# A two-layer decoder on one core: new orders of the second layer's pieces on five engines, and thirty constant products on TensorE

## The chip, the cores and the metric

The kernel runs on one core of a Trainium2 chip. The metric is the device time of one execution in microseconds, taken as the median of a few runs. Times inside the execution are us from the first instruction of the profiled one.

## The reference

`x` is [4, 256, 256]: four samples of 256 tokens with 256 features. Two layers follow each other, each with an attention, an attention to a context `ctx_512` [4, 256, 64] and a feed-forward part, every part in the form `x = x + f(layernorm(x))`. The change lies in the second layer:

```python
x = x + _L1_attn_ref(_layernorm(x, axis=-1), L1_attn_w_qkv, L1_attn_b_qkv, L1_attn_w_out, L1_attn_b_out)
x = x + _L1_xattn_ref(_layernorm(x, axis=-1), ctx_512, L1_xattn_Wq, L1_xattn_Wkv_expand, L1_xattn_Wout)
x = x + _L1_ffn_ref(_layernorm(x, axis=-1), L1_ffn_gate_weight, L1_ffn_w_gate, L1_ffn_w_up, L1_ffn_w_down)
```

The first has 16 heads of 16 features. The second has 16 heads whose queries come from `x` and whose keys and values come from the context, with a causal mask. The third is a mixture of 28 experts of width 176: a softmax of 28 gate values for each token picks the six largest, each token goes through its six experts (`silu(x @ wg) * (x @ wu) @ wd`), and the results are added with the normalized gate values as weights.

## The kernel before, in words

The program is written for each engine by hand. `plan()` (L160) lays down the sequence of pieces. For the second layer it reads `ORDERS` (L44), five strings, one for each engine: PE (TensorE), DVE (VectorE), ACT (ScalarE), POOL (GpSimd) and SP (the DMA queue). A name such as `xe_t.0.1@6` is a piece with its arguments, and after the @ the PSUM bank into which TensorE writes. Each engine runs its own string strictly in that order. Within the pieces semaphores say when data is there: a piece waits for what it reads and for its bank to be free, and all that stands behind it on its engine waits with it.

The pieces of a sample b of the second layer, in the order of their dependence:

- Self attention. `l1_tr` transposes normalized tokens, `a_mm.b.0..2` makes q, k and v (four products of 128x256 in each piece; a product of f32 operands has two records in the trace, so x8). They are written to memory by `a_wr` and read back in another layout by `a_rd` (both on SP), v is transposed by `vtr.b.0` and `vtr.b.1`. Then sixteen units i, four for each sample: `us.i` scores (products with only 32 rows), its maximum on VectorE and exponentials on ScalarE, `un.i` sums on VectorE and the scaling on GpSimd (L2555), `ut.i` transposes and their copies, `upv.i` for two units the products with v. `a_out` brings the result to memory and back, and `ao_m.b` is the output product and the addition to `x`.
- Attention to the context. `xp_stat`, `xp_xh`, `xp_tr` and `xp_q` make the queries, `x_kv` the keys and values, `xs.i`, `xt.i` and `xpv.i` are scores, transposes and products for 32 units, `xe_t.b.0`, `xe_t.b.1`, `xe_o` and `xe_m` finish the sample.
- Routing. `rt_stat.b` takes mean and variance on VectorE and then the power -0.5 of two columns on GpSimd (L2502). `rt_xh` (VectorE, L1986) scales the rows, `rt_tr` transposes them, `rt_g` makes the gate values, `rt_k` picks six experts, `rk` counts with a triangular product, and `rt_p` computes a place for each copy of a token (L2040). `sc.b.0` to `sc.b.3` on GpSimd are three indirect DMAs each (L2566), twelve for a sample, 48 in all, that scatter the rows to the experts' places in memory. `rt_xh.b` waits for the scatters of sample b - 2.

The experts begin when all 48 scatters have landed (`ldx(0)` on SP waits for the four semaphores `xg0` to `xg3`). They read blocks of 128 rows, and add their results to memory with indirect DMAs.

A constant product is one call of `mm` in `warm(t, n)` (L780): identb (128x128, bf16) times negm (128x512, bf16) into a bank whose contents are not read. The kernel has some of them already, among them ten before `l1_tr.0`, four as `w.0.4`, and eleven before the experts. `room(u)` (L776) waits until the bank of u is free.

Of the kernel before, what the change touches and what calls it, by code (L numbers as in the profile page):

```python
# [33 lines left out]
def blocks_of(p):  # L34
# [27 lines left out]
    "DVE": (  # L62
# [24 lines left out]
    "POOL": (  # L87
# [72 lines left out]
def plan():  # L160
    p = Plan()
# [174 lines left out]
def program(nc, D):  # L336
    ctx = ExitStack()
    with ctx:
        P = plan()
# [424 lines left out]
        def _(e):  # L764
# [735 lines left out]
            for name, args, only in P.seq:  # L1500
                if name in mine and only in (None, "PE"):
                    mine[name](*args)
# [1213 lines left out]
```

## Time and profile before

| | us |
|---|---|
| median of 3 runs | 805.77 |
| lowest and highest | 803.81, 811.96 |
| profiled execution, its own time | 799.24 |
| its span, first to last instruction | 797.3 |
| TensorE busy (share of the span) | 695.9 (87%) |
| VectorE, ScalarE, GpSimd busy | 475.7, 324.9, 306.4 |
| mean granted TensorE clock | 0.946 |

The profiled execution has 1.9 us outside its span, and it is 6.5 us shorter than the median of the runs. TensorE's granted clock is told as a share of full speed: 1.0 is 2.4 GHz and 0.5 is 1.2 GHz. In the timeline the second layer lies between about 301 and 592.

### The profile page before, as it was taken

The numbers are of one execution on the slowest core, as the hardware profiler recorded it, in microseconds if no ns is written. First come the engines' busy times: TensorE is split into PE (matmuls) and PEld (weight loads), VectorE is DVE, ScalarE is ACT, GpSimd is POOL, SyncE is SP. The second block draws the span as 40 slices with busy tenths as digits, with TensorE's granted clock in tenths as the row PEclk, the third lists the DMA queues.
The fourth block names the chain that finished last, engine by engine and source line by source line (L and its number), as shares of the span: only waits on it lengthen the run. The fifth ranks groups of instructions, "written<-read, shape, count | busy, mean of one in ns | idle before, by whom it ended". The sixth has DMA issues, their size and how long they took to land.

```text
span 797.3 us, 14703 instructions
## 1 busy us (share of the span) xinstructions
PE 695.9 (87%) x4777; PEld 499.0 (63%) x4777; DVE 475.7 (60%) x1369; ACT 324.9 (41%) x982; POOL 306.4 (38%) x290
## 2 busy tenths in 40 slices
PE   7899999999878998898998999997339999999990
PEld 5767777767634675677765776775216666666650
DVE  2566668888767727536673757565404555555564
ACT  2464645656411611445546467773102222222210
POOL 3053435445410003123220312326644666666661
PEclk9999999999999999979999799999569999999995
DMA  8999999000242014613000006312945777777768
GB/s 326 279 349 350 350 347 374 5 1 12 96 167 97 1 38 153 175 40 101 33 15 14 1 28 256 148 51 77 380 166 111 138 136 138 132 131 135 139 84 234
DMA packets 83607, 115.79 MB, mean 145 GB/s; under 512 B 7036, under 2 KB 74829, under 8 KB 82510
## 3 DMA queue, kind: packets, MB, share of 16 engines
q1 hardware_dynamic: 69708, 97.96, 37.9%
q0 software_dynamic: 13104, 16.52, 12.5%
q8 instruction: 40, 0.66, 0.3%
q10 hardware_dynamic: 722, 0.38, 0.2%
q14 instruction: 33, 0.27, 0.1%
HBM read 58.21 MB, written 56.63 MB: 144 GB/s over the span
## 4 chain that ended last, share of the span: by engine, by line
PE 37%; issue 5%; POOL 4%; DMA 3%; DVE 2%; ACT 2%; SPq 1%; DVEq 0%; POOLq 0%; ACTq 0%
PE PS L766 29%; PE PS L774 8%; POOL xg L2566 3%; POOL y L2582 1%; DMA y<-fwd,xh 1%; DMA yb<-y 1%; DVE R L1887 1%; ACT R L2354 1%; DMA y<-fwd,xT 0%; SPq L750 0%; ACT R L2136 0%; ACT R L2408 0%; DVE R L1940 0%; DMA xg<-xr,pos 0%; DVE R L1894 0%
## 5 line engine op out<-in xcount | busy, mean ns | idle before, releaser
L766 PE MATMUL PS<-R 32*128 32x128 f32 (+11 forms) x1196 | 151.0, 373 | 13.4 <-DVE R L2015 3.3
L766 PE MATMUL PS<-W_all,fgu 128*128 x450 | 128.1, 434 | 2.2 <-DVE fgu L2088 2.0
L766 PEld LDWEIGHTS PS<-R 32*128 32x128 f32 (+5 forms) x1196 | 93.1, 189 | 50.3 <-issue 29.3
L766 PEld LDWEIGHTS PS<-W_all,fgu 128*128 128x128 f32 x450 | 82.5, 190 | 36.4 <-issue 3.2
L2136 ACT ACTIVATE R<-PS 128x512 f32<-128x512 f32 (+5 forms) x164 | 79.9, 540 | 47.8 <-PE PS L774 35.0
L774 PE MATMUL PS<-ident,R 128*128 128x128 f32 x600 | 88.3, 287 | 9.9 <-POOL R L2555 3.9
L2582 POOL DMA_INDIRECT y<-fwd,xh x45 | 70.1, 1557 | 55.3 <-DVE fwd L2102 48.0
L774 PEld LDWEIGHTS PS<-ident,R 128*128 128x128 f32 x600 | 68.7, 148 | 34.2 <-issue 19.2
L2555 POOL TENSOR_TENSOR R<-R 128x1024 f32<-128x1024 f32 x16 | 30.3, 1900 | 100.3 <-DVE R L1896 100.3
L2502 POOL TENSOR_TENSOR rs<-rs,mh 128x1 f32<-128x1 f32 x48 | 26.9, 562 | 105.7 <-DVE rs L1524 105.4
L2512 POOL TENSOR_TENSOR R<-R 128x512 f32<-128x512 f32 x44 | 44.9, 1042 | 56.8 <-DVE R L1623 56.8
L2136 ACT ACTIVATE fgu<-PS 128x512 f32<-128x512 f32 (+1 forms) x38 | 22.5, 591 | 100.7 <-PE PS L774 98.6
L2582 POOL DMA_INDIRECT y<-fwd,xT x30 | 46.7, 1557 | 21.8 <-DVE fwd L2102 16.3
L1608 DVE TENSOR_REDUCE R<-PS 128x2 f32<-128x512 f32 x64 | 41.1, 684 | 20.8 <-PE PS L766 20.5
L2218 ACT ACTIVATE R<-PS,R 128x256 f32<-128x256 f32 x88 | 40.4, 473 | 28.9 <-DVE R L1615 28.9
L766 PE MATMUL PS<-negm,identb 128*128 128x512 bf16 (+1 forms) x164 | 38.1, 350 | 15.3 <-POOL fwd L2574 12.0
L2102 DVE TENSOR_SCALAR fwd<-PS,fwd 128x256 f32<-128x256 f32 x75 | 36.3, 484 | 23.4 <-PE PS L766 17.1
L2463 ACT ACTIVATE fwd<-PS 128x176 f32<-128x176 f32 x75 | 23.8, 317 | 57.4 <-PE PS L766 57.4
L766 PE MATMUL PS<-xT,fgu 48*128 48x256 f32 (+1 forms) x194 | 44.0, 431 | 1.0 <-ACT xT L2136 0.7
L2354 ACT ACTIVATE R<-PS,R 128x128 f32<-128x128 f32 x128 | 34.6, 396 | 16.8 <-DVE R L1887 16.7
L2077 DVE TENSOR_TENSOR fwd<-PS,fwd 128x176 f32<-128x176 f32 x38 | 13.0, 341 | 40.2 <-ACT fwd L2463 40.0
L766 PEld LDWEIGHTS PS<-xT,fgu 48*128 48x128 f32 (+1 forms) x194 | 28.1, 202 | 14.1 <-issue 8.8
(290 smaller groups left out, 1369.3 us busy)
## 6 DMA issues: line engine op xcount, KB each, us to landing
xg<-zrow SPq DMA_DIRECT2D x28, 1088.0 KB, 12.2
W_all<-in_wgu SPq DMA_DIRECT2D x2, 3360.0 KB, 16.0
W_all<-in_wgu SPq DMA_DIRECT2D x1, 6720.0 KB, 25.3
xh<-xg SPq DMA_DIRECT2D x45, 136.0 KB, 2.7
R<-in_wqkv SPq DMA_DIRECT2D x1, 4096.0 KB, 18.2
xT<-xg SPq DMA_DIRECT2D x30, 136.0 KB, 2.9
y<-zrow SPq DMA_DIRECT2D x3, 1152.0 KB, 11.7
scrq<-bqkv SPq DMA_DIRECT2D x12, 256.0 KB, 2.8
```

The costliest lines, as they stand in the source:

```text
L766: return e.matmul(out, l, r, start=start, stop=stop, skip_group_check=True)
L774: return e.transpose(out, a, ident[:, :] if idt is None else idt)
L1608: own.mark(e.tensor_reduce(mx[s][:, :, hh], us[hh].t[:, :].rearrange("p (q k) -> p q k", q=2), X, ALU.max))
L2102: e.tensor_scalar(ys[j % 3], u.t[:, 0:256], w[:, 6:7], None, ALU.mult).then_inc(u.free, 1)
L2136: return e.activation(out, a, ACT.Copy)
L2218: a = e.activation(Pr[2 * (j % 3) + hh][:, qc, :], us[hh].t[:, qc * 256:qc * 256 + 256], ACT.Exp, bias=nb[s][:, qc, hh:hh + 1], scale=SA, ...
L2354: a = e.activation(Pu[m][:, g, :], us[jj].t[:, r * 128:r * 128 + 128], ACT.Exp, bias=mxx[m][:, g:g + 1], scale=1.0)
L2502: e.tensor_tensor(v[1], v[0], mh[:, 0:1], ALU.pow).then_inc(sem("rstd"), 1)
L2512: e.tensor_tensor(p, p, rc[j % 2][:, :, hh:hh + 1].to_broadcast([128, 2, 256]), ALU.mult).then_inc(sem("norm"), 1)
L2555: e.tensor_tensor(Pu[m], Pu[m], rcu[m].rearrange("p (g o) -> p g o", o=1).to_broadcast([128, 8, 128]), ALU.mult).then_inc(sem("un"), 1)
L2566: e.indirect_dma_start(out=D["xg"][:, :], out_offset=bass.IndirectOffsetOnAxis(ap=posi[b % 2][:, i:i + 1], axis=0), in_=xr[:, i // 6, :], ...
L2582: e.indirect_dma_start(out=D[f"y{y}"][:, :], out_offset=bass.IndirectOffsetOnAxis(ap=xb[j % NX][:, 268:269].bitcast(I32), axis=0), in_=ys[ ...
```

## The change

All five strings are partly put into another order. No piece is added or left out in them. On GpSimd `rt_stat.1` stood behind `sc.0.0` and stands behind all twelve scatters of sample 0; `rt_stat.2` stood behind `sc.1.0` and now stands ahead of it; `rt_stat.3` stood behind `sc.2.1` and stands behind all twelve scatters of sample 2; `xp_stat.0` moves ahead of `un.8`. On SP `a_wr.1.1` goes before `a_rd.0.1`. On TensorE, VectorE and ScalarE the moves are swaps of near neighbours. On TensorE these are, among some twelve, `vtr.0.0` before `a_mm.2.2`, `x_kv.0.1` before `ut.1`, `ut.7` before `us.9` and `rt_g.0` before `xp_q.2.1`, and on ScalarE `xt.3` before `xs.4`.

A piece of TensorE can now carry a number behind a %, and the program then issues that many constant products before it, into the bank of the piece, after waiting for that bank. Seven pieces have one: `vtr.0.1` 3, `ut.5` 4, `vtr.3.0` 6, `vtr.3.1` 5, `xe_t.0.0` 3, `xt.31` 5, `xe_t.3.0` 4, thirty products in all.

```diff
--- before.py
+++ after.py
     "PE": (
...
-        "a_mm.1.1@7 a_mm.1.2@6 l1_tr.4@7 l1_tr.5@7 l1_tr.6@6 a_mm.2.0@7 a_mm.2.1@6 us.0 us.1 us.2 a_mm.2.2@7 "
-        "vtr.0.0@6 vtr.0.1@7 ut.0 vtr.1.0@6 vtr.1.1@7 ut.1 us.3 x_kv.0.1@6 x_kv.0.2@6 upv.1 ut.2 us.4 "
...
-        "x_kv.1.0@6 x_kv.1.1@7 upv.5 ut.6 ao_m.0@7 us.8 us.9 ut.7 vtr.3.0@7 upv.7 vtr.3.1@6 us.10 xp_tr.0@6 "
...
+        "a_mm.1.1@7 a_mm.1.2@6 l1_tr.4@7 l1_tr.5@7 l1_tr.6@6 a_mm.2.0@7 a_mm.2.1@6 us.0 us.1 us.2 vtr.0.0@6 "
+        "a_mm.2.2@7 vtr.0.1@7%3 ut.0 vtr.1.0@6 vtr.1.1@7 x_kv.0.1@6 ut.1 us.3 x_kv.0.2@6 upv.1 ut.2 us.4 "
+        "l1_tr.7@7 us.5 a_mm.3.0@7 a_mm.3.1@6 ut.3 a_mm.3.2@7 upv.3 vtr.2.0@7 us.6 ut.4 vtr.2.1@6 us.7 ut.5%4 "
+        "x_kv.1.0@6 x_kv.1.1@7 upv.5 ut.6 ao_m.0@7 us.8 ut.7 us.9 vtr.3.0@7%6 upv.7 vtr.3.1@6%5 us.10 "
...
+        "xt.5 xt.6 xt.7 xpv.5 xp_tr.1@7 us.12 xpv.7 us.13 us.14 xe_t.0.0@6%3 xe_t.0.1@6 ao_m.2@6 ut.12 "
...
+        "xt.30 rt_tr.2@6 xt.31%5 rt_g.2@7 xpv.31 xe_t.3.0@6%4 xe_t.3.1@7 rk.2@6 xe_o.3@7 xe_m.3@7 rt_tr.3@6 "
+        "rt_g.3@7 rk.3@6 "),
...
     "ACT": (
...
-        "xs.2 xs.3 xt.2 xs.4 xt.3 xt.4 xs.5 xs.6 xs.7 xt.5 x_kv.2.0 xt.6 xt.7 x_kv.2.1 us.12 xp_tr.1 us.13 "
+        "xs.2 xs.3 xt.2 xt.3 xs.4 xt.4 xs.5 xs.6 xs.7 xt.5 x_kv.2.0 xt.6 xt.7 x_kv.2.1 us.12 us.13 xp_tr.1 "
...
     "POOL": (
-        "l1_stat.2.4 l1_stat.4.6 l1_stat.6.8 l1_init un.0 un.1 un.2 un.3 un.4 un.5 un.6 un.7 un.8 xp_stat.0 "
-        "un.9 un.10 xp_stat.1 un.11 un.12 un.13 xp_stat.2 un.14 rt_stat.0 un.15 xp_stat.3 sc.0.0 rt_stat.1 "
-        "sc.0.1 sc.0.2 sc.0.3 sc.1.0 rt_stat.2 sc.1.1 sc.1.2 sc.1.3 sc.2.0 sc.2.1 rt_stat.3 sc.2.2 sc.2.3 "
+        "l1_stat.2.4 l1_stat.4.6 l1_stat.6.8 l1_init un.0 un.1 un.2 un.3 un.4 un.5 un.6 un.7 xp_stat.0 un.8 "
+        "un.9 un.10 xp_stat.1 un.11 un.12 un.13 xp_stat.2 un.14 rt_stat.0 un.15 xp_stat.3 sc.0.0 sc.0.1 "
+        "sc.0.2 sc.0.3 rt_stat.1 rt_stat.2 sc.1.0 sc.1.1 sc.1.2 sc.1.3 sc.2.0 sc.2.1 sc.2.2 sc.2.3 rt_stat.3 "
         "sc.3.0 sc.3.1 sc.3.2 sc.3.3 "),
     "SP": (
-        "a_wr.0.0 a_wr.0.1 a_wr.0.2 a_rd.0.0 a_wr.1.0 a_rd.0.1 a_rd.0.2 ld_m4 a_rd.1.0 a_wr.1.1 a_wr.1.2 "
+        "a_wr.0.0 a_wr.0.1 a_wr.0.2 a_rd.0.0 a_wr.1.0 a_wr.1.1 a_rd.0.1 a_rd.0.2 a_wr.1.2 a_rd.1.0 ld_m4 "
         "a_rd.1.1 a_wr.2.0 a_rd.1.2 a_wr.2.1 a_wr.2.2 a_rd.2.0 a_rd.2.1 a_rd.2.2 a_out.0 a_wr.3.0 a_wr.3.1 "
-        "a_rd.3.0 a_rd.3.1 a_wr.3.2 a_rd.3.2 a_out.1 a_out.2 a_out.3 ld_w.0 ld_w.1 "),
+        "a_wr.3.2 a_rd.3.0 a_rd.3.1 a_rd.3.2 a_out.1 a_out.2 a_out.3 ld_w.0 ld_w.1 "),
 }
...
     def __init__(self):
         self.seq, self.fills = [], {}
         self.k, self.f = [0] * 8, [0] * 8
-        self.items, self.slot = [], {}
+        self.items, self.slot, self.warm = [], {}, {}
 
     def add(self, name, *args, banks=(), told=True, only=None):
         self.seq.append((name, args, only))
...
     for engine, order in ORDERS.items():
         pieces[engine] = []
         for piece in order.split():
+            piece, _, n = piece.partition("%")
             piece, _, bank = piece.partition("@")
             name, *args = piece.split(".")
+            if n:
+                p.warm[(name, *(int(a) for a in args))] = int(n)
             pieces[engine].append((name, [int(a) for a in args], [int(b) for b in bank]))
     p.items = [(name[0], args[0]) for name, args, _ in pieces["PE"] if name in ("us", "xs")]
     p.slot = {v: k for k, v in enumerate(p.items)}
...
                     "mp": mp, "et": et, "eu": eu, "eh": eh, "ed": ed, "w": w}
             for name, args, only in P.seq:
                 if name in mine and only in (None, "PE"):
+                    if (name, *args) in P.warm:
+                        u = fill(name, *args)
+                        room(u)
+                        warm(u.t[:, :], P.warm[(name, *args)])
                     mine[name](*args)
```

## Rows read from the trace of the kernel before

**Rows 1.** The page: busy tenths and clock in 40 slices of 19.9 us.
```profile
PE   7899999999878998898998999997339999999990
...
POOL 3053435445410003123220312326644666666661
PEclk9999999999999999979999799999569999999995
```

**Rows 2.** The chain that ended last, 560 to 595: start, us, what.
```profile
562.12 0.58 POOL rs L2502
...
573.70 0.96 POOL xg L2566
...
587.61 2.43 DMA xg<-xr,pos
...
592.52 2.21 DMA xh<-xg
```

**Rows 3.** Timeline of GpSimd, 509 to 575: start, us, instruction, idle before.
```profile
509.38 0.57 POOL L2502 TENSOR_TENSOR rs<-rs,mh 128x1 f32<-128x1 f32 x1 [13.27 <-DVE rs L1524]
...
540.38 0.57 POOL L2502 TENSOR_TENSOR rs<-rs,mh 128x1 f32<-128x1 f32 x1 [8.90 <-DVE rs L1524]
...
541.86 1.04 POOL L2566 DMA_INDIRECT xg<-xr,pos  x1 [0.20 <-issue]
...
552.20 0.96 POOL L2566 DMA_INDIRECT xg<-xr,pos  x1 [0.30 <-issue]
554.81 0.96 POOL L2566 DMA_INDIRECT xg<-R  x1 [1.66 <-DVE R L2040]
...
562.12 1.12 POOL L2502 TENSOR_TENSOR rs<-rs,mh 128x1 f32<-128x1 f32 x2
...
573.70 0.96 POOL L2566 DMA_INDIRECT xg<-xr,pos  x1 [2.95 <-DVE pos L2040]
```

**Rows 4.** Timeline of VectorE, 554 to 560, same columns.
```profile
554.36 0.17 DVE L2040 CAST R<-R 128x12 int32<-128x12 f32 x1
...
559.98 0.15 DVE L1524 TENSOR_SCALAR rs<-mv 128x1 f32<-128x1 f32 x1
```

**Rows 5.** 323 to 541: us; busy PE, PEld, DVE, ACT, POOL; clock; DMA share, GB/s.
```profile
323.00:541.00 218.00, 201.83 (x1686) 153.35 (x1684) 131.43 (x277) 128.03 (x377) 52.15 (x44) 0.93 0.22 74
```

**Rows 6.** Timeline of TensorE, constant products and three waits.
```profile
301.09 2.33 PE L766 MATMUL PS<-negm,identb 128*128 128x512 bf16 x10
...
337.32 2.95 PE L774 MATMUL PS<-ident,R 128*128 128x128 f32 x24 [2.57 <-POOL R L2555]
...
377.20 1.09 PE L774 MATMUL PS<-ident,R 128*128 128x128 f32 x8 [1.36 <-POOL R L2555]
...
424.12 0.40 PE L766 MATMUL PS<-R 128*17 128x256 f32 x2 [1.67 <-ACT SelT L2136]
...
588.89 3.89 PE L766 MATMUL PS<-negm,identb 128*128 128x512 bf16 x11 [11.96 <-POOL fwd L2574]
```

**Rows 7.** Timeline of TensorE, the same kinds of work at either clock.
```profile
354.10 6.40 PE L766 MATMUL PS<-xT,fgu 128*128 128x256 f32 x16
...
367.35 1.54 PE L774 MATMUL PS<-ident,R 128*128 128x128 f32 x12
...
383.32 2.74 PE L774 MATMUL PS<-ident,R 128*128 128x128 f32 x12
...
394.07 3.62 PE L766 MATMUL PS<-xT,xq 128*128 128x256 f32 x16
...
445.13 3.54 PE L766 MATMUL PS<-fgu,bqkv 128*128 128x256 f32 x8 [0.92 <-DVE fwd L1963]
...
504.90 1.99 PE L766 MATMUL PS<-fgu,fwd 128*128 128x256 f32 x8 [0.32 <-ACT fwd L2136]
```

**Rows 8.** Clock in single microseconds, same columns as group 5.
```profile
384.00:385.00 1.00, 1.00 (x6) 1.00 (x5) 1.00 (x2) 1.00 (x5) 0.00 (x0) 0.50 0.00 0
...
387.00:388.00 1.00, 1.00 (x30) 0.80 (x23) 0.97 (x1) 1.00 (x6) 0.00 (x0) 1.00 0.05 16
```

51 rows, old and new, of the table ORDERS are left out of this document.

## The prediction

> **What bounds the kernel now.** I read the page's slices first [rows 1]: TensorE is at 8 or 9 tenths nearly everywhere, except in the 29th and 30th slice (558 to 598), where it shows 3 tenths and GpSimd 6 or 7. So the second layer has two parts: a long one held by TensorE, and an end held by something else. The chain that ended last names it [rows 2]: `rt_stat.3` on GpSimd (L2502) at 562.12, the first scatter of sample 3 (L2566) at 573.70, the last one at 587.61, its landing, and the first block of the experts. GpSimd's timeline shows how it came there [rows 3]. `rt_stat.2` waited 8.90 us and ran at 540.38, nine scatters of sample 1 ran from 541.86 to 553.2, six of sample 2 began at 554.81, `rt_stat.3` ran at 562.12, the last six of sample 2 followed, and after 2.95 us of waiting for its places came sample 3. VectorE had the second variance of `rt_stat.3` at 559.98 + 0.15 = 560.13 [rows 4], so GpSimd's queue had already cost it 2 us. From 323 to 541 the bound is TensorE: 201.83 us busy of 218, so 16.2 us without work, at a mean clock of 0.93 [rows 5]. If the clock is at 1.0 or 0.5, a mean of 0.93 is 0.14 of the stretch, 30.5 us, at the lower level, and running at the upper one would shorten it by at most half of that, 15 us.
>
> **The order of GpSimd, the largest term.** A scatter occupies GpSimd's queue for (587.61 - 573.70) / 11 = 1.265 us [rows 2]. Now `rt_stat.2` stands ahead of all twelve scatters of sample 1 and waits for the same variance as before, so nothing of sample 1 is issued before 541.86. The change gives away three scatters that used to run in that wait. Then: twelve of sample 1 from 541.86 to 541.86 + 12 x 1.265 = 557.0; twelve of sample 2 up to 572.2, since their places are there at 554.36 + 0.17 = 554.53 [rows 4]; and only then `rt_stat.3`. In the trace six scatters from 554.81 are followed by it after 7.31 us, 0.28 us less than six times 1.265 [rows 3], so it begins at about 572.0 instead of 562.12, 9.9 us later: nine scatters more in front of it (three given away, six of sample 2), 11.4 us, less the 1.7 us that GpSimd used to wait at 554.81, with 0.2 of rounding between the two sums. What hangs on it goes one after another: rows scaled on VectorE, transposes, copy, gate products, the choice, the count, the places. That took 573.70 - 562.12 = 11.58 us, in a stretch where TensorE's clock is mostly at half already [rows 1], and I see no reason for it to change. Sample 3 then has its twelve scatters still to issue. So the end of the scatters moves by +9.9 us, and with it the experts, which wait for all 48. Bounds: nothing below 7.6 (the six scatters of sample 2 alone, if the three given away were caught up elsewhere), nothing above 11.4 (no idle time won back). `rt_stat.1` behind all of sample 0 costs nothing by the same sum: GpSimd stood idle for 13.27 us ahead of it, until its variance came [rows 3], and nine more scatters there fill 9 x 1.265 = 11.4 us of that. `xp_stat.0` ahead of `un.8` puts two powers, 1.12 us by the row of `rt_stat.3`, in front of the scaling of one unit, and `us.10`, `xp_tr.0` and `x_kv.1.2` stand in front of its `ut.8` on TensorE and hide that.
>
> The Trainium skill (DMA: Bandwidth & Descriptors, the anatomy of a DMA on the GpSimd path) would speak against this term: dispatch takes some 50 ns there, generation of descriptors is small, and most of the fixed 2 us is completion, which doesn't hold the queue. By it nine scatters would delay `rt_stat.3` by an estimated 0.5 us and the term would vanish. The rows have 1.265 us of the queue for each, so I go by them.
>
> **The constant products.** Ten take 2.33 us at full clock, 0.23 each, and eleven take 3.89 us at half, 0.35 each [rows 6]. Nine of the thirty (before `xt.31` and `xe_t.3.0`, 2.1 us) come behind `xe_m.2`; there TensorE is up to 10 us ahead of GpSimd once `rt_stat.3` waits in its queue, so they are free, and without that cover they would cost 2.1. Of the other 21, three before `vtr.0.1` lie ahead of the wait of 2.57 us for `un.0`, and four before `ut.5` ahead of the wait of 1.36 us for `un.6` [rows 6]: free. Fourteen are left (`vtr.3.0`, `vtr.3.1`, `xe_t.0.0`), 14 x 0.23 = 3.3 us. Some lie in short waits for evictions: I take 2.3, bounds 0 and 4.9 (all at half clock).
>
> What they can give back is clock. Sixteen products of `a_mm.3` took 6.40 us at half clock against 3.62 for sixteen like them at full, 2.8 more; twelve transposes at 383.32 took 2.74 against 1.54, 1.2 more; `ao_m.2` took 3.54 against 1.99, 1.55 more [rows 7]. These three are 5.5 us. The products stand beside the second and third, and the spreading of `x_kv.0.1` and `x_kv.0.2` between score units, whose products use 32 rows, may help the first. I take 1.2 + 1.55 + half of 2.8 = 4.15, bounds 0 and 5.5 (and 15 for everything, which nothing in the change reaches).
>
> Here too a page has a rule: the Trainium skill (TensorE: Matmul & The Clock Gate, PE-mode transpose) says that transposes don't count as busy for the clock. That would make the products next to `vtr` and `xe_t` worth more than I give them. In the trace the clock was 0.50 at 384 and 1.00 at 387 with only transposes between 383.3 and 386.1 [rows 7, 8], so the trace doesn't agree.
>
> **The other orders.** ScalarE's `xt.3` before `xs.4` goes at the wait of 1.67 us of `xpv.3` for a copy [rows 6]: I take 1.2, since the exponentials of `xs.4` move back. `vtr.0.0` ahead of `a_mm.2.2` puts four transposes in front of the products on whose eviction `un.0` waits on VectorE, and `ut.0` with it: 4/12 of 1.54 or of 2.74 us [rows 7], 0.5 to 0.9, taken as -0.6. On SP `a_wr.1.1` waits for ScalarE before `a_rd.0.1`, so the k of sample 0 is read later by about one projection piece (1.99 us for one like it, [rows 7]), while TensorE does `a_mm.1.2`, `l1_tr` and `a_mm.2`, which cover it, and which would be its price with no cover; behind it `a_rd.0.2` and `ld_m4` are covered the same way, up to the start of `us.0`. Some ten more swaps, each with one instruction's or one copy's length at stake, get at 14.5 us of other waits (16.2 less 1.67): I take 0.5 in all, bounds -2 and +3. Sum of this part: 1.2 - 0.6 + 0.5 = +1.1.
>
> **Sum.** Until `rt_stat.2` the layer gains -2.3 + 4.15 + 1.1 = 2.95, so 3 us; bounds -4 (no clock, products at 3.3, swaps bad) and +8. The end loses 9.9. The net is +6.9. Against the profiled execution: 799.24 + 6.9 = 806.1. That execution is 6.5 us below the median, which I take for the spread of the runs and keep as an offset: 805.77 + 6.9 = **812.7**. A measurement of this kernel tells about 1% (8 us) from no change, as its own three runs are 8 us apart.
>
> **The rivals.**
> - Not slower, even faster: the long part gains more than the end loses. The place is 323 to 541, the price is what waits and clock hold, 16.2 + 15 us at most; it decides from 9.9 us of gain on. For it: the two are large, and 21 products and most swaps stand there. Against: the named waits and slow pieces are only 1.67, 2.57, 1.36 and 5.5. With 13 us the time would be 805.77 + 9.9 - 13 = 802.7. Chance 0.08.
> - Slower by over 1%: the products hold nothing (their clock falls in other places than they stand, such as among the score units) and are paid in full, and the swaps lose 1 us: gain -3, so 818.7. For it: none of the products stands among the score units. Chance 0.2.
> - Transposes don't count for the clock, contrary to 384 to 387: then the long transposing stretches ran slow for want of other work, and the products win all 5.5 and 1.5 more: gain 6, so 809.7. Chance 0.12. The page on TensorE named above states this rule.
> - The scatters don't hold the queue while they stand in a row, so that the end doesn't move, and the gain of 3 stays: 802.8. Against it: every row of L2566. Chance 0.05. It is what the page on DMA named above would give.
> - My forecast has the remaining 0.55; its own range is 809 to 816.
>
> **The numbers.** The range reaches from 804 to 819: below lie nearly all of the first and fourth case (0.13 less a little), above some of the second (0.1). Slower by over 1% is above 813.8: the second case nearly whole (0.19), a third of the forecast (0.18) and a little of the third, 0.4 in all. Faster by over 1% is below 797.7: 0.05 out of the first and fourth. Within 1%: 0.55.
>
> **What would show it.** In the profile after, GpSimd has 24 scatters in one row from some 539 to 569 and then `rt_stat.3`; no scatter of sample 1 before `rt_stat.2`; the time from L2502 to the first scatter of sample 3 stays 11.6 us, and from there to the experts stays as it is. `rt_stat.2` itself shows the gain of the long part: 540.38 before, 537.4 by my sum. The clock in 323 to 541 should be above 0.93, and the row of `ao_m.2` near 2 us. The prediction is wrong if `rt_stat.2` moves by much more than 3 us either way, or if sample 2 is not behind sample 1 without a pause.

## The result, and the profile after

| | us |
|---|---|
| before, median of 6 runs (lowest, highest) | 803.87 (799.47, 811.96) |
| after, median of 6 runs (lowest, highest) | 817.48 (813.94, 822.8) |
| ratio after to before, 95% interval | 1.0199 (1.0167 to 1.0231) |
| profiled execution after: own time, span, clock | 813.94, 812.1, 0.934 |

The change makes the kernel 2% slower, 13.6 us between the medians and 16 by the ratio, where 6.9 were forecast. The ratio leaves out before's execution of 811.96, which is over 1.5% above its fastest. The profiled execution of after is the shortest of its six. Other executions show granted clocks down to 0.922.

In the page of after, three rows answer to [rows 1]. A slice is now 20.3 us.

```profile
PE   8999999999888988899998999995239999999990
...
POOL 3043435454410003221310405117353666666662
PEclk9999999999989999998898899998559999999995
```

TensorE still stands at 8 or 9 tenths up to a hole of two or three slices. GpSimd has a hole of its own now, the 1 1 in its 26th and 27th slice, 507 to 548, where it had 3 and 2 tenths before.

GpSimd's timeline answers to [rows 3]. In after L2502 has become L2510 and L2566 has become L2574. Between the rows shown at 545.88 and 561.14 stand eleven more scatters, between 561.14 and 575.05 ten, and between 587.62 and 601.61 ten, all 1.26 or 1.27 us apart but for the first two of samples 1 and 3 (1.35 and 1.34).

```profile
509.88 0.96 POOL L2574 DMA_INDIRECT xg<-R  x1 [0.30 <-issue]
513.44 0.57 POOL L2510 TENSOR_TENSOR rs<-rs,mh 128x1 f32<-128x1 f32 x1 [2.60 <-DVE rs L1532]
...
544.38 0.55 POOL L2510 TENSOR_TENSOR rs<-rs,mh 128x1 f32<-128x1 f32 x1 [29.65 <-DVE rs L1532]
545.12 0.55 POOL L2510 TENSOR_TENSOR rs<-rs,mh 128x1 f32<-128x1 f32 x1 [0.19 <-DVE rs L1532]
545.88 1.04 POOL L2574 DMA_INDIRECT xg<-xr,pos  x1 [0.21 <-issue]
...
561.14 0.96 POOL L2574 DMA_INDIRECT xg<-R  x1 [0.30 <-issue]
...
575.05 0.96 POOL L2574 DMA_INDIRECT xg<-R  x1 [0.30 <-issue]
576.04 1.12 POOL L2510 TENSOR_TENSOR rs<-rs,mh 128x1 f32<-128x1 f32 x2
587.62 1.04 POOL L2574 DMA_INDIRECT xg<-xr,pos  x1 [10.46 <-DVE pos L2048]
...
601.61 0.96 POOL L2574 DMA_INDIRECT xg<-xr,pos  x1 [0.30 <-issue]
```

Read from the top: `rt_stat.1` waits 2.60 us where it waited 13.27 [rows 3], since nine more scatters fill that wait. Then GpSimd stands idle for 29.65 us in front of `rt_stat.2`, though three scatters of sample 1 ran in that time before; this is its hole on the page. Behind it come 24 scatters in a row, 0.30 us apart, and `rt_stat.3` starts at 576.04, 31.66 us after `rt_stat.2`. Before, it was 562.12 - 540.38 = 21.74 [rows 3]. From `rt_stat.3` to the first scatter of sample 3 it is 11.58 us in both.

The chain that ended last, 570 to 602, answers to [rows 2]:

```profile
575.05 0.96 POOL xg L2574
576.04 0.58 POOL rs L2510
576.72 0.42 DVE xr L1994
577.27 1.10 PE PS L778 x4
578.40 0.61 ACT xT L2144
579.05 1.92 PE PS L770 x8
...
587.62 1.04 POOL xg L2574
...
601.61 2.43 DMA xg<-xr,pos
```

The chain goes back through `rt_stat.3` into the last scatter of sample 2, so `rt_stat.3` is held by the queue: VectorE had its second variance at 564.57 + 0.15, 11 us before.

```profile
564.57 0.15 DVE L1532 TENSOR_SCALAR rs<-mv 128x1 f32<-128x1 f32 x1
```

The windows show the long part (as [rows 5], and then from the ten constant products ahead of `l1_tr.0` to `rt_stat.2`):

```profile
323.00:541.00 218.00, 204.29 (x1674) 153.35 (x1674) 129.10 (x269) 125.52 (x372) 48.78 (x40) 0.94 0.22 76
303.00:544.00 241.00, 223.10 (x1775) 166.53 (x1773) 144.96 (x317) 132.01 (x387) 55.43 (x56) 0.94 0.23 79
```

The first row is to be held beside [rows 5]. The clock is 0.94 for 0.93, and TensorE is busy 2.5 us longer in the same 218 us (204.29 for 201.83), but that is no gain: `rt_stat.2` comes 241.6 us after the start of the layer (544.38 - 302.79) for 239.3 before (540.38 - 301.09). So the 14.8 us between the two spans are: 1.7 up to the start of the second layer, in unchanged code; 2.3 up to `rt_stat.2`; 9.9 between `rt_stat.2` and `rt_stat.3`; 0.1 up to the last scatter; and 0.8 in the experts, unchanged code again.

### The profile page after: what moved, and what is told of

Read it like the earlier page. It is cut to its first block, busy times and chain, and to the rows that moved or that the text cites. A ratio compares the mean times of both kernels' runs of the same rounds, so it can differ in the third digit from the quotient of the medians.

```text
span 812.1 us, 14763 instructions
## 1 busy us (share of the span) xinstructions
PE 709.5 (87%) x4807; PEld 504.3 (62%) x4807; DVE 476.0 (59%) x1369; ACT 324.6 (40%) x982; POOL 306.3 (38%) x290
## 4 chain that ended last, share of the span: by engine, by line
PE 66%; DVE 13%; issue 10%; POOL 4%; DMA 3%; ACT 3%; SPq 1%; POOLq 0%; PEldq 0%; DVEq 0%; ACTq 0%; PEld 0%
PE PS L770 53%; PE PS L778 13%; POOL xg L2574 3%; DVE R L1616 2%; DVE st L1523 1%; DMA x<-in_x 1%; DMA yb<-y 1%; DMA y<-fwd,xh 1%; ACT R L2226 1%; DVE mv L1525 1%; ACT xT L2144 1%; POOL R L2563 0%; DVE rs L1532 0%; DVE R L1902 0%; SPq L754 0%
## 5 line engine op out<-in xcount | busy, mean ns | idle before, releaser
L770 PEld LDWEIGHTS PS<-W_all,fgu 128*128 128x128 f32 x450 | 83.2, 192 | 37.5 <-issue 4.8
L2510 POOL TENSOR_TENSOR rs<-rs,mh 128x1 f32<-128x1 f32 x48 | 27.0, 564 | 125.4 <-DVE rs L1532 125.1
L770 PE MATMUL PS<-negm,identb 128*128 128x512 bf16 (+1 forms) x194 | 49.9, 381 | 14.6 <-POOL fwd L2582 12.0
L2590 POOL DMA_INDIRECT y<-fwd,xT x30 | 46.7, 1557 | 21.8 <-DVE fwd L2110 16.3
L770 PEld LDWEIGHTS PS<-negm,identb 128*128 128x128 bf16 x194 | 18.1, 104 | 38.5 <-issue 24.0
L770 PE MATMUL PS<-xT,fgu 48*128 48x256 f32 (+1 forms) x194 | 40.4, 409 | 1.5 <-DVE bqkv L1881 0.8
L2144 ACT ACTIVATE xT<-PS 128x256 f32<-128x256 f32 (+1 forms) x32 | 13.4, 441 | 69.5 <-PE PS L778 69.3
## 6 DMA issues: line engine op xcount, KB each, us to landing
R<-in_wqkv SPq DMA_DIRECT2D x1, 4096.0 KB, 18.1
```

Source lines behind the costliest of these rows:

```text
L770: return e.matmul(out, l, r, start=start, stop=stop, skip_group_check=True)
L2144: return e.activation(out, a, ACT.Copy)
L2510: e.tensor_tensor(v[1], v[0], mh[:, 0:1], ALU.pow).then_inc(sem("rstd"), 1)
L2590: e.indirect_dma_start(out=D[f"y{y}"][:, :], out_offset=bass.IndirectOffsetOnAxis(ap=xb[j % NX][:, 268:269].bitcast(I32), axis=0), in_=ys[ ...
```

## The experiments

Each row below is one profiled execution, and the ratio is that of the timed runs. "Long part" is the distance from the ten constant products ahead of `l1_tr.0` to the first power of `rt_stat.2`, "end" from there to `rt_stat.3`. "Half clock" is how much of the long part TensorE's granted clock was at the lower level: the sum of (1 - clock) / 0.5 over windows of 1 us. In e13, e14 and e15 the first of the ten records is missing; 0.23 us is added for it.

| kernel | long part | end | half clock | ratio to before, 95% |
|---|---|---|---|---|
| before | 239.3 | 21.7 | 30.7 | 1 |
| after | 241.6 | 31.7 | 27.3 | 1.0199 (1.0167 to 1.0231) |
| e1 before, GpSimd's powers as after | 239.2 | 31.8 | 30.7 | 1.0173 (1.0133 to 1.0213) |
| e2 after, GpSimd's powers as before | 248.8 | 22.3 | 44.3 | 1.0105 (1.0079 to 1.0130) |
| e3 after, no constant products | 249.7 | 31.7 | 51.2 | 1.0214 (1.0179 to 1.0250) |
| e4 before, all thirty products | 244.5 | 22.6 | 37.5 | 1.0089 (1.0060 to 1.0119) |
| e5 before, eleven products | 245.8 | 21.7 | 51.2 | 1.0102 (1.0081 to 1.0123) |
| e6 as e2, without those eleven | 248.8 | 22.3 | 51.2 | 1.0055 (1.0025 to 1.0085) |
| e7 before, `xt.3` swap | 236.1 | 21.7 | 27.3 | 0.9965 (0.9937 to 0.9993) |
| e8 before, `ut.7` swap | 245.8 | 21.7 | 47.7 | 1.0049 (1.0019 to 1.0078) |
| e9 before, early swaps | 246.1 | 21.7 | 51.2 | 1.0016 (0.9983 to 1.0048) |
| e10 as e7, seven products | 242.4 | 22.4 | 41.0 | 0.9971 (0.9939 to 1.0003) |
| e11 as e7, `rt_stat.3` earlier | 235.9 | 19.0 | 27.3 | 0.9945 (0.9905 to 0.9985) |
| e12 as e6, `ut.7` back | 245.8 | 22.2 | 54.6 | 1.0028 (0.9993 to 1.0062) |
| e13 as e7, three products | 245.0 | 22.4 | 47.8 | 1.0016 (0.9983 to 1.0050) |
| e14 as e7, late swaps | 236.9 | 22.2 | 27.3 | 1.0013 (0.9984 to 1.0043) |
| e15 as e7, eleven products | 242.1 | 21.7 | 41.0 | 0.9991 (0.9966 to 1.0017) |

**How far one profile can be trusted here.** Kernels e7 and e13 issue the same instructions on TensorE until behind `us.14`. Their windows from 340 to 400 (columns as in [rows 5]), e7 first:

```profile
340.00:400.00 60.00, 55.43 (x425) 45.92 (x425) 34.59 (x52) 30.05 (x91) 16.94 (x11) 0.89 0.19 58
```

```profile
340.00:400.00 60.00, 55.46 (x394) 44.35 (x394) 32.35 (x50) 26.44 (x80) 15.63 (x11) 0.76 0.19 58
```

The same code had a clock of 0.89 in one and 0.76 in the other, and counted from the maximum of `us.0` on VectorE the maximum of `us.11` came 6.3 us later. So the length of the long part in one profile says little below 6 us. Two things can be used. One is the distance between the maxima of two neighbouring units on VectorE, where all kernels with an edit agree against all kernels without it. The other is the ratio of the timed runs.

**e1 and e2, the order of GpSimd.** e1 is the kernel before with only these moves; e2 is the kernel after with only these undone:

```diff
-        "un.9 un.10 xp_stat.1 un.11 un.12 un.13 xp_stat.2 un.14 rt_stat.0 un.15 xp_stat.3 sc.0.0 rt_stat.1 "
-        "sc.0.1 sc.0.2 sc.0.3 sc.1.0 rt_stat.2 sc.1.1 sc.1.2 sc.1.3 sc.2.0 sc.2.1 rt_stat.3 sc.2.2 sc.2.3 "
+        "un.9 un.10 xp_stat.1 un.11 un.12 un.13 xp_stat.2 un.14 rt_stat.0 un.15 xp_stat.3 sc.0.0 sc.0.1 "
+        "sc.0.2 sc.0.3 rt_stat.1 rt_stat.2 sc.1.0 sc.1.1 sc.1.2 sc.1.3 sc.2.0 sc.2.1 sc.2.2 sc.2.3 rt_stat.3 "
```

> The kernel before with only the three rt_stat pieces moved on GpSimd, as the change has them. Theory A (each scatter holds GpSimd's queue for 1.265 us, and rt_stat.3 stands behind nine more of them): rt_stat.3 begins 31.7 us after rt_stat.2 instead of 21.7, the time is 9.9 us above before, ratio about 1.012. Rival B (the queue is not held, the end of the change is late for another reason): ratio 1.000.

> The changed kernel with the three rt_stat pieces of GpSimd back in their old places. Theory A: 9.9 us below the changed kernel, so what is left against before is the long part alone: +2 to +4 us, ratio 1.003 to 1.005. If the products and swaps gain as I forecast and the one profile after was a slow one by its clock: -3 us, ratio 0.996. Rival B: no different from the changed kernel, ratio 1.017 to 1.020.

GpSimd's timeline of e1:

```profile
542.74 0.55 POOL L2502 TENSOR_TENSOR rs<-rs,mh 128x1 f32<-128x1 f32 x1 [29.70 <-DVE rs L1524]
...
573.55 0.96 POOL L2566 DMA_INDIRECT xg<-R  x1 [0.30 <-issue]
574.53 1.13 POOL L2502 TENSOR_TENSOR rs<-rs,mh 128x1 f32<-128x1 f32 x2
586.11 1.04 POOL L2566 DMA_INDIRECT xg<-xr,pos  x1 [10.46 <-DVE pos L2040]
```

The long part is that of before to 0.1 us (239.2 for 239.3), and so is every unit in it to 0.2 us. The end is 31.79 us for 21.74, 10.0 more, and the 11.58 behind it are the same. That is the term of 9.9 alone, and Rival B is out. The ratio of 1.0173 is 13.9 us of 803.9, and 9.9 us are 1.0123, a little under its interval; the other 4 are not in the stretch that the edit touches (in e1's profile the second layer itself starts 2.5 us later, behind unchanged code), and their cause stays open. e2 has nearly the end of before again and still costs 1.0105, 8.4 us, more than the 1.003 to 1.005 expected: the long part does not gain 3 us, it loses. Between e2 and after the same moves make 7.6 us, less than the 9.4 of their rows.

**e3 and e4, the constant products.** e3 is after with every number behind a % taken away; e4 is before with all seven numbers added:

```diff
-vtr.0.1@7%3  ut.5%4  vtr.3.0@7%6  vtr.3.1@6%5  xe_t.0.0@6%3  xt.31%5  xe_t.3.0@6%4
+vtr.0.1@7    ut.5    vtr.3.0@7    vtr.3.1@6    xe_t.0.0@6    xt.31    xe_t.3.0@6
```

> The changed kernel without its thirty constant products, all orders kept. Theory C (the products are paid for nearly in full and return no clock): 2 to 4 us below the changed kernel, so +10 to +12 against before, ratio 1.013 to 1.015. Theory D (the products hold the clock, and it is the swaps that cost): equal to the changed kernel or up to 4 us above it, ratio 1.018 to 1.024.

> The kernel before, all its orders kept, with the thirty products in front of the same seven pieces. Theory C (they are paid and return nothing): +2 to +4 us, ratio 1.003 to 1.005, with more half clock between 323 and 541 than they save. Theory D (they hold the clock): -2 to -4 us, ratio 0.995 to 0.998.

e3 against after is within the intervals (1.0214, 1.0199): on the new orders the thirty neither pay nor cost anything that can be told. By the two intervals anything from 5 us gained to 3 us lost is left (an estimate), so e3 alone would also fit its Theory D, that they hold the clock. e4 speaks against it: they cost 1.0089 on the orders of before, above even the 1.003 to 1.005 of the theory that they are paid for. Every unit of e4 stands where it stood in before to 0.2 us up to `us.10`, so the seven ahead of `vtr.0.1` and `ut.5` are free, as said. Its mean clock over all runs is 0.931, that of the runs of before beside them 0.941: no gain of clock is seen.

**e5 and e6, the eleven ahead of `vtr.3.0` and `vtr.3.1`.** e5 has them alone; e6 is e2 without them:

```diff
-vtr.3.0@7 upv.7 vtr.3.1@6
+vtr.3.0@7%6 upv.7 vtr.3.1@6%5
```

> The kernel before with only the eleven products before vtr.3.0 and vtr.3.1. In the profile of the run with all thirty in the old order everything up to us.10 stood within 0.2 us of before and us.11 was 4.5 us late. Theory E (these eleven are the loss: 2.4 us of their own work, and a stretch of half clock moved onto the query products behind them): us.11 again some 4 us late, time +2.5 to +4.5 us, ratio 1.003 to 1.006. Rival F (the loss was chance, of where the clock happened to fall): us.11 late by no more than 2.5 us and the ratio at 1.000 to 1.003.

> The changed kernel with the old GpSimd places of rt_stat and without the eleven products before vtr.3.0 and vtr.3.1, the nineteen others kept. Theory E: 3 to 4 us below the same kernel with them, so ratio 1.006 against before. Theory G (with the new order the half clock falls there anyway, as in the run without any product): equal to the same kernel with them, ratio 1.010 or more.

By the times they cost: 1.0102 with them alone (1.003 to 1.006 was expected), and 1.0105 goes to 1.0055 without them. The rows don't show where. In e5's profile `us.4` is 2.7 us late already, ahead of any product. From `us.9` to `us.11` it is 16.5 us in before, and 19.8 in e5 with the eleven, but also 19.8 in e9 below without them, where the clock fell in the same place; and it is 20.1 in e2 and in e6. e15 below comes back to this.

**e7, `xt.3` ahead of `xs.4` on ScalarE.**

```diff
-        "xs.2 xs.3 xt.2 xs.4 xt.3 xt.4 xs.5 xs.6 xs.7 xt.5 x_kv.2.0 xt.6 xt.7 x_kv.2.1 us.12 xp_tr.1 us.13 "
+        "xs.2 xs.3 xt.2 xt.3 xs.4 xt.4 xs.5 xs.6 xs.7 xt.5 x_kv.2.0 xt.6 xt.7 x_kv.2.1 us.12 xp_tr.1 us.13 "
```

> The kernel before with the one swap on ScalarE, xt.3 ahead of xs.4. My step gave it 1.2 us of the 1.67 us wait of xpv.3. If right: xs.6 comes 1.2 to 1.7 us earlier in the profile, ratio 0.998. If the exponentials of xs.4 give it all back: xs.6 unmoved, ratio 1.000.

In TensorE's timeline of e7 `xpv.3` follows with no wait, where it had 1.67 us for the copy on ScalarE [rows 6]:

```profile
423.18 1.25 PE L766 MATMUL PS<-R 32*128 32x128 f32 x10
424.05 0.40 PE L766 MATMUL PS<-SelT,R 128*17 128x256 f32 x2
```

Every unit up to `xs.5` is that of before to 0.1 us, and from `xs.6` on all are 3.1 to 3.2 us early. The distance from `xs.5` to `xs.6` is 2.8 us in all eleven profiles with the swap. Without it, it is 6.0 in before and e1, and 4.4 in e4, e5, e8 and e9, where the clock was at full there. So the swap itself is worth 1.6 us, and the other 1.6 are clock.

**e8 and e12, `ut.7` ahead of `us.9`.** e8 is before with this swap; e12 is e6 with it undone:

```diff
# PE
-ao_m.0@7 us.8 us.9 ut.7 vtr.3.0@7
+ao_m.0@7 us.8 ut.7 us.9 vtr.3.0@7
# ACT
-ut.6 us.8 ut.7 us.9 vtr.3.0
+ut.6 us.8 ut.7 vtr.3.0 us.9
```

> The kernel before with ut.7 ahead of us.9 on TensorE and vtr.3.0 ahead of us.9 on ScalarE, VectorE's order as in both kernels (us.9, then ut.7). Theory H (VectorE's copy of ut.7 stands behind the maximum of us.9, which now comes later, so upv.7 and us.10 come later): us.9 about 1 us late and us.10 or us.11 1 to 2 us late, ratio 1.001 to 1.003. Otherwise, as my sum had it for such swaps: within 0.5 us, ratio 1.000.

> The changed kernel with three parts undone: rt_stat's places on GpSimd, the eleven products before vtr.3.0 and vtr.3.1, and ut.7 ahead of us.9 (with vtr.3.0 on ScalarE). What stays are the other swaps and nineteen products. With ut.7's swap the same kernel was at 1.0055. If the swap costs 2 us at us.9 and nothing is made up: ratio 1.002 to 1.003, us.9 no later than us.8. If it is made up behind: 1.005.

VectorE's timeline, before and then e8 (L1887 is a unit's maximum, L1903 the copy of `ut.7`, L1894 the sum of `un.8`):

```profile
382.37 2.38 DVE L1887 TENSOR_REDUCE R<-PS 128x8 f32<-128x1024 f32 x2 [0.89 <-PE PS L766]
384.66 0.68 DVE L1903 COPY SelT<-PS 128x512 f32<-128x512 f32 x1
...
386.75 1.22 DVE L1894 TENSOR_REDUCE R<-R 128x8 f32<-128x1024 f32 x1
```

```profile
386.13 1.23 DVE L1887 TENSOR_REDUCE R<-PS 128x8 f32<-128x1024 f32 x1 [0.89 <-PE PS L766]
389.36 1.23 DVE L1887 TENSOR_REDUCE R<-PS 128x8 f32<-128x1024 f32 x1 [2.01 <-PE PS L766]
390.50 0.68 DVE L1903 COPY SelT<-PS 128x512 f32<-128x512 f32 x1
...
392.59 1.22 DVE L1894 TENSOR_REDUCE R<-R 128x8 f32<-128x1024 f32 x1
```

Before, the maxima of `us.8` and `us.9` stand back to back. With the swap TensorE makes eight transposes and only then `us.9`, and VectorE waits 2.01 us. VectorE's own order was left as it is: the copy of `ut.7` stays behind the maximum of `us.9`, so the transposes that were moved forward gain nothing. The distance from `us.8` to `us.9` is 3.2 us in the five profiles with the swap, and 1.2 in all others. That is 2.1 us. The ratios point the same way, 1.0049 for e8 and 1.0055 to 1.0028 from e6 to e12, though e6 and e12 overlap.

**e9 and e14, the other swaps.** e9 is before with the moves up to `us.4` and SP's (`vtr.0.0` ahead of `a_mm.2.2` and `x_kv.0.1` ahead of `ut.1` on TensorE, and their fellows):

```diff
# PE
-us.2 a_mm.2.2@7 vtr.0.0@6 vtr.0.1@7 ut.0 vtr.1.0@6 vtr.1.1@7 ut.1 us.3 x_kv.0.1@6
+us.2 vtr.0.0@6 a_mm.2.2@7 vtr.0.1@7 ut.0 vtr.1.0@6 vtr.1.1@7 x_kv.0.1@6 ut.1 us.3
# SP
-a_wr.1.0 a_rd.0.1 a_rd.0.2 ld_m4 a_rd.1.0 a_wr.1.1 a_wr.1.2
+a_wr.1.0 a_wr.1.1 a_rd.0.1 a_rd.0.2 a_wr.1.2 a_rd.1.0 ld_m4
```

> The kernel before with the early part of the new order alone: on TensorE vtr.0.0 and x_kv.0.1, on ScalarE us.2, ut.0 and their neighbours, the first row of VectorE, and SP's row. My step had -0.6 for vtr.0.0 and nothing for the rest. Theory I (these swaps cost): us.0 0.6 us late, as in all three profiles with the new order, us.3 to us.5 0.6 us late or more at equal clock, ratio 1.001 to 1.004. Rival (they spread the score units and keep the clock): us.5 earlier by 2 us or more, ratio below 0.999.

e14 is e7 with all moves of the change from `us.12` on, without products, of which this is the core:

```diff
# PE
-upv.15 xt.8 xp_q.2.1@7 rt_g.0@6
+upv.15 xt.8 rt_g.0@6 xp_q.2.1@7
-xe_t.1.0@7 xs.19 xe_t.1.1@7 xt.18 xpv.17 xe_o.1@6 xp_tr.3@7
+xe_t.1.0@7 xe_t.1.1@7 xs.19 xt.18 xpv.17 xp_tr.3@7 xe_o.1@6
```

> The kernel before with the xt.3 swap and all moves of the change from us.12 on, on TensorE, VectorE and ScalarE, without constant products and with GpSimd as before. The prediction gave the swaps other than two +0.5 us in all. Theory: they cost 0.7 us between us.15 and xs.30 (xs.16 half a us, xs.26 a little, partly won back), as all profiles with them show, and nothing between us.14 and us.15: ratio 0.9975. Rival: they are worth the 0.5 us of the prediction, ratio 0.996. Rival: they cost 3 us or more, which would make them the missing loss of the change with the old places on GpSimd: ratio above 1.000.

All six profiles with the early moves have `us.0` 0.6 us later than before, and no other has. The late moves cost 0.8 us between `us.15` and `xs.30`, again in all six profiles with them and in no other (up to 0.2). Both sizes are too small for the ratios. e9's interval holds 1. e14's ratio of 1.0013 lies above the 0.9975 expected, which is outside its interval (0.9984 to 1.0043), though that interval overlaps e7's: what the late moves cost beyond their 0.8 us is not shown. The moves between these two groups were never run alone. In the five profiles that have them (after, e2, e3, e6 and e12; on VectorE `xp_xh.0` goes ahead of `un.8`, on GpSimd `xp_stat.0`) `us.9` to `us.10` is 8.9 us, and 9.5 in all others, a gain of 0.6.

**e10, e13 and e15, the products on top of e7.** They add the seven (3 ahead of `vtr.0.1`, 4 ahead of `ut.5`), the three ahead of `xe_t.0.0`, and the eleven:

```diff
e10: +vtr.0.1@7%3  +ut.5%4
e13: +xe_t.0.0@6%3
e15: +vtr.3.0@7%6  +vtr.3.1@6%5
```

> The kernel before with xt.3 ahead of xs.4 on ScalarE and only the seven products that lie in waits (three before vtr.0.1, four before ut.5). If covered products cost nothing and hold the clock: mean clock above that of the kernel with the swap alone, ratio 0.994 to 0.996. If they neither cost nor hold: ratio 0.9965, as with the swap alone. If they cost their own work: 0.998 to 0.999.

> The kernel before with the xt.3 swap, and of the thirty constant products only the three before xe_t.0.0. The prediction gave them 0.7 us of their own time and 1.55 us of gain at ao_m.2. Theory: they start the projection behind them at a lower granted clock, or simply stand in the way. In the profiles so far the distance between the maxima of us.14 and us.15 is 15.4 to 16.1 us without them and 17.7 to 18.0 with them, so I expect 17.5 to 18 there, a loss of 2 us, and 800.5 against 798.8 with the swap alone, ratio to before 0.998. Rival (the prediction's term): the distance shrinks to 14.5 or less and the ratio is 0.995. Rival (chance of the clock): the distance stays at 15.4 and the ratio at 0.9965.

> The kernel before with the xt.3 swap, and of the thirty constant products only the eleven before vtr.3.0 and vtr.3.1. Theory of a plain price: 11 x 0.23 = 2.5 us between the maxima of us.9 and us.11, ratio 0.9965 + 0.003 = 0.9997. Theory of a price with the clock behind it, by the kernel of the eleven alone (1.0102): 5 to 8 us, ratio 1.003 to 1.006. Rival, free (they fill waits and hold the clock): 0.9965.

e10 is e7 (0.9971, 0.9965): the seven show no cost and no gain. In e13 the distance from `us.14` to `us.15` is 17.8 us, and in all six profiles with these three products it is 17.7 to 17.9, without them 15.3 to 16.2. TensorE's timeline of e13 shows the products and what follows, to be held beside the row of `ao_m.2` [rows 7]:

```profile
445.84 1.06 PE L769 MATMUL PS<-negm,identb 128*128 128x512 bf16 x2 [0.33 <-issue]
446.69 1.06 PE L777 MATMUL PS<-ident,R 128*128 128x128 f32 x4
448.56 1.12 PE L777 MATMUL PS<-ident,R 128*128 128x128 f32 x4 [0.81 <-DVE fwd L1970]
450.60 3.75 PE L769 MATMUL PS<-fgu,bqkv 128*128 128x256 f32 x8 [0.92 <-DVE fwd L1970]
454.15 1.91 PE L777 MATMUL PS<-ident,R 128*128 128x128 f32 x8
455.85 3.96 PE L769 MATMUL PS<-xT,xq 128*128 128x256 f32 x16
```

The products run in a half-clock stretch themselves (0.43 us each; one of the three has no record), `ao_m.2` behind them takes 3.75 us, as slow as before (3.54), and the next eight transposes 1.91, where they had 1.04 at full clock. The stretch is 13.6 us long for 10.2 in e7. It is 13.6 or 13.7 in all six profiles with the three products, 10.2 or 10.3 in ten of the eleven without them and 6.8 in the last (e3). `us.15` comes 2.4 us later than `us.14` would have it. By the start times 0.85 us of that is for two of the products, so 1.3 for three, and the rest is the longer stay at the lower level.

e15 has one of the things wanted from the eleven, at 391.89 and 394.53 four transposes of `vtr.3.0` and `vtr.3.1` at full clock:

```profile
389.98 2.08 PE L769 MATMUL PS<-negm,identb 128*128 128x512 bf16 x5 [0.22 <-issue]
391.89 0.60 PE L777 MATMUL PS<-ident,R 128*128 128x128 f32 x4
...
393.44 1.25 PE L769 MATMUL PS<-negm,identb 128*128 128x512 bf16 x5
394.53 0.61 PE L777 MATMUL PS<-ident,R 128*128 128x128 f32 x4
...
399.29 1.97 PE L777 MATMUL PS<-ident,R 128*128 128x128 f32 x8
401.05 4.04 PE L769 MATMUL PS<-xT,xq 128*128 128x256 f32 x16
```

But at 399.29, five microseconds behind the last of them, eight transposes run at half clock again (1.97) and the projection takes 4.04 for 3.62 [rows 7]. From `us.9` to `us.11` it is 19.2 us for 16.5 in e7, so 2.7 arise here, and the ratio is 0.9991 to e7's 0.9965: 2.1 us, about the plain price of 11 x 0.23, though within the two intervals. Not all of the 2.7 is the products': e13, which has none of them, has 18.1 with a slow stretch as long, 3.4 us, in the same place. e5's 8 us are not borne out by this. By the rows the eleven cost between nothing (e5 beside e9, e2 beside e6) and 2.7 us (e15), by the times 2 to 4 in e15 and e6.

**e11, `rt_stat.3` earlier, on top of e7.** What e1 showed, turned round:

```diff
-sc.2.0 sc.2.1 rt_stat.3 sc.2.2 sc.2.3
+sc.2.0 rt_stat.3 sc.2.1 sc.2.2 sc.2.3
```

> The kernel before with xt.3 ahead of xs.4 on ScalarE and, on GpSimd, rt_stat.3 three scatters earlier (behind sc.2.0), the opposite of what the change did. By the queue theory rt_stat.3 now waits for its variance (about 560.2 on before's clock instead of 562.1), the places come at 571.7 while sample 2's last scatter leaves at about 572.8, so the first scatter of sample 3 is 0.9 us earlier: the distance from rt_stat.2 to the first scatter of sample 3, 33.3 us before, is 32.4; ratio 0.9955 against 0.9965 for the swap alone. If the queue theory is wrong: 33.3.

```profile
554.33 0.96 POOL L2566 DMA_INDIRECT xg<-R  x1 [0.30 <-issue]
556.39 0.57 POOL L2502 TENSOR_TENSOR rs<-rs,mh 128x1 f32<-128x1 f32 x1 [1.10 <-DVE rs L1524]
557.12 0.55 POOL L2502 TENSOR_TENSOR rs<-rs,mh 128x1 f32<-128x1 f32 x1 [0.17 <-DVE rs L1524]
...
568.22 0.96 POOL L2566 DMA_INDIRECT xg<-R  x1 [0.30 <-issue]
569.49 0.96 POOL L2566 DMA_INDIRECT xg<-xr,pos  x1 [0.30 <-issue]
```

Now the power waits 1.10 us for its variance instead of standing behind scatters, and the first scatter of sample 3 follows sample 2 without a wait: 32.12 us after `rt_stat.2`, for 33.32 before. e11 has the lowest ratio of all, 0.9945 (0.9905 to 0.9985), about 4 us faster than the kernel before and 20 faster than after; against e7 alone the difference of 1.2 us is shown by the rows, not by the times.

## Why the prediction was half right

**What bounds the kernel: right.** The chain after goes through GpSimd's queue as it did before.

**The order of GpSimd, +9.9: right to 0.1 us in the rows.** 9.9 in after, 10.0 in e1, with the 24 scatters in a row, `rt_stat.2` ahead of all of sample 1, and 11.58 us behind `rt_stat.3` as forecast. By the dispatch time of some 50 ns in the Trainium skill (DMA: Bandwidth & Descriptors, the anatomy of a DMA on the GpSimd path) nine scatters would cost an estimated half microsecond of the queue. The runs don't agree: each holds it for 1.265 us. That rival (802.8) is out.

**"What they can give back is clock", +4.15: this is the step that failed.** No run shows a gain of clock from any of the products. The seven show neither cost nor gain (e10). The three ahead of `xe_t.0.0`, which should have made `ao_m.2` 1.55 us shorter, leave it at 3.75 us, and the slow stretch around them is longer (e13). Behind the eleven `vtr.3.0` and `vtr.3.1` run at full clock, and the clock falls a few microseconds later (e15). As for `a_mm.3`, in after it took 3.72 us for 6.40 [rows 7], which looks like the gain hoped for; but e2 has the same TensorE order and took 6.53:

```profile
353.11 3.72 PE L770 MATMUL PS<-xT,fgu 128*128 128x256 f32 x16
```

```profile
359.28 6.53 PE L770 MATMUL PS<-xT,fgu 128*128 128x256 f32 x16
```

It is a matter of where the slow stretches of that one execution lie. The error in method is to have read three slow rows of one profile as three places that can be cured.

**The products' own price, -2.3: too small by the single runs.** "Seven free" holds (e4, e10). Nine behind `xe_m.2` show no cost in after: the end is 31.7 us with them and without (e3). The three cost 2.4 (e13) where 0.7 was put, the eleven up to 2.7 (e15): 2.4 to 5.1 in all. The upper bound of 4.9 was also misread. It takes 0.35 us for a product at half clock, from the eleven before the experts [rows 6], but the clock rose within that row: its first products stand 0.43 apart and its last 0.22. All fourteen at half clock would be 6.0. On the new orders no price was measured at all (e3).

**The other orders, +1.1: sized right in two of three terms.** `vtr.0.0` cost the 0.6 us forecast. `xt.3` gave 1.6 us, or 3.1 with the clock, for 1.2 forecast. But the "some ten more swaps", put at +0.5, held one of 2.1 us of loss (`ut.7`, e8), late ones of 0.8 (e14) and a gain of 0.6 ahead of `us.10`. With 3.1 for `xt.3` the part is 3.1 - 0.6 - 2.1 - 0.8 + 0.6 = +0.2, and with 1.6 it is -1.3, in place of +1.1.

**The sum.** The long part was forecast to gain 2.95. By these terms it loses between 2.4 - 0.2 = 2.2 and 5.1 + 1.3 = 6.4, and with the 9.9 of the end that is 12.1 to 16.3, around the 13.6 of the medians and the 16 of the ratio. The fit is partly luck: the terms are not independent of the clock, e3 leaves at most 3 us for the products in after, and e1 alone, with the 9.9 and nothing else, was timed at 13.9. So the end is shown; how the rest divides between products, swaps and clock is not. In its sign this was the second rival (the products hold nothing and the swaps lose), at 818.7 the nearest case to the 817.48 measured; it had a chance of 0.2. "The prediction is wrong if `rt_stat.2` moves by much more than 3 us": it moved by +4.0 instead of -3.0 in the profile of after, 1.7 of it ahead of the second layer.

**Transposes don't count: its gain did not come.** The Trainium skill (TensorE: Matmul & The Clock Gate, PE-mode transpose) says that they don't count as busy in the way other products do. By that rule products beside `vtr` and `xe_t` would be worth the most. e13 and e15 put them exactly there, and neither got faster (1.0016 and 0.9991, 0.9965 for e7 without them). The rule itself is not settled by this, nor by the rise of the clock between 384 and 387: up to 383.3 TensorE had been busy with 32 score products, and the rise may as well be due to them.

**Open.** Why the same instructions run at a clock of 0.89 in one execution and 0.76 in another (e7, e13). Why e1, e2, e4, e5 and e14 all came out slower than expected from their rows, beyond their intervals: in each the mean clock over its runs (0.926 to 0.932) was below that of the runs of before beside it (0.938 to 0.941), and e1, e14 and before have none of the new products, so the products alone are not the cause. And whether the products lower the clock on average (0.926 to 0.937 over the runs of e4, e5, e10, e13 and e15) or only meet it by chance. The rows show the granted clock, and the runs can't tell more.

## What to carry to other kernels

Ask of a moved instruction what its queue holds in front of it: on GpSimd nine scatters at 1.265 us each cost ten microseconds, and moving it three scatters the other way won 1.2. A piece brought forward on one engine wins nothing where its consumer keeps its old place: `ut.7` was brought forward on TensorE, but its copy stayed behind the next maximum on VectorE, and 2.1 us were lost. Before a slow stretch of the clock is costed as something to be cured, see in a second execution that it lies in the same place; filler beside it showed no cost only where a wait hid it, and in no run a gain that stands out of the intervals.

## What the runs showed of the hardware

- The half-clock stretches of the same TensorE instructions move from execution to execution: a clock of 0.89 and 0.76 over 60 us in two profiles (e7, e13), and 6.3 us of difference at `us.11`. Over the seventeen kernels, one profile each, they make 27.3 to 54.6 us of the long part.
- An indirect DMA holds GpSimd's queue for 1.265 us, and what stands behind it on that engine waits: nine more of them in front of one small instruction made it 9.9 us (after) and 10.0 us (e1) later.
- Constant products beside a slow stretch did not raise the granted clock: in e13 three of them are themselves slow, and the lower level lasts 13.6 us for 10.2, as in all six profiles with them.
- A cure of 1.67 us of waiting was worth 3.1 where the work behind it had been slow (e7), and 1.6 beside kernels where it had not (e4, e5, e8, e9).
